# An attention block with quantised feed forward: the bf16 high part of q and k is written straight from PSUM

## The chip, the cores and the metric

The kernel runs on one core of a Trainium2 chip. The core has five engines with instruction streams of their own: TensorE (PE in the profile) for matrix products into PSUM, VectorE (DVE), ScalarE (ACT), GpSimd (POOL) and SyncE (SP), which here only starts DMA transfers. They run side by side and wait for one another through semaphores. Loading TensorE's weights is shown apart, as PEld. The metric is the device time of one execution, in microseconds (us).

## The reference

Sixteen sequences of 256 tokens of width 128 go through one transformer layer: an attention with 16 heads of width 8 whose weights come from distances, a feed forward on int8 values, and a layer norm behind each. Cut to what is computed:

```
def _shepards_mha(Q, K, V):
    q2 = jnp.sum(Q * Q, axis=-1, keepdims=True)
    k2 = jnp.sum(K * K, axis=-1, keepdims=True)
    sq = q2 + jnp.swapaxes(k2, -1, -2) - 2.0 * jnp.einsum('bhqd,bhkd->bhqk', Q, K)
    dist = jnp.sqrt(jnp.maximum(sq, 0.0))
    W = (SHEP_EPS + dist) ** (-SHEP_P)
    W = W / (SHEP_EPS + jnp.sum(W, axis=-1, keepdims=True))
    return jnp.einsum('bhqk,bhkd->bhqd', W, V)

Xn = (X - mu) / jnp.sqrt(var + LN_EPS)
P = jnp.einsum('btd,ed->bte', Xn, W_in) + b_in        # split into Q, K, V, G for 16 heads
O = G * A                                             # A = _shepards_mha(Q, K, V)
attn = X + jnp.einsum('btd,ed->bte', O, W_out) + b_out
x = _layernorm(X + attn)

q_lhs = jnp.clip(jnp.round(lhs / lhs_scale), -127, 127).astype(jnp.int8)   # lhs = x, a scale for each row
acc = jax.lax.dot_general(q_lhs, q_rhs, ..., preferred_element_type=jnp.int32)
x = _layernorm(x + acc.astype(jnp.float32) * lhs_scale * rhs_scale)
```

## The kernel before, in words

**Batches and steps.** A batch is one sequence. Two batches (GB = 2) form a group, eight groups (NG = 8) are worked off in eight steps s = 0 to 7, and a tail finishes what is open. The steps overlap: in step s the distances and weights of group s are computed, the projections of group s+1 are made, the values of groups s-2 and s-1 are weighed, and feed forward runs for group s-3. A call such as `project_qk(s + 1, 1)` names a group and one of its two batches.

**A batch's way through one PSUM bank, `pm`.** Everything in this list uses `pm`, one after the other. PE transposes the normalised x (`x_transpose`), ACT copies it out (`evict_xT`, into xnT), PE projects q and k (`project_qk`, 128x512 in fp32), ACT evicts them twice (`qk_evict`: Square into `squares`, Copy into `rest`), PE adds the squares of each head (`head_sums`), DVE copies the sums, 48 partitions by 256, beside q and k in `rest` (`evict_head_sums`), PE projects v and g (`project_vg`), and ACT, for some early batches DVE, evicts them into `vg_stage` (`evict_vg`).

**The split.** The distances are wanted nearly in fp32 but computed with bf16 products, so q, k and the head sums, 128x768 in `rest`, are split into three bf16 levels in `parts` (`parts_sb` in the rows): level 0 is the value rounded to bf16, level 1 the rest rounded, level 2 the rest of that. `split` does this on POOL with two casts and two subtracts; DVE does it for batch 0 (`split_first_batch`). SP stores the levels and sums to DRAM (`send`) and reads them back laid out as operands (`fetch`, into qop and kop, counted by `parts_out` and `op_in`).

**Distances and weights.** For each pair of heads PE makes squared distances in one of two buffers (`distances`, sq_ps0 and sq_ps1), and DVE clamps them into `wts` in SBUF (`clamps`, eight pieces for a batch). ACT takes the logarithm of four pairs at a time (`ln`, a 128x4096 piece) and then a sigmoid (`sig`), between which its function table has to be loaded anew. POOL squares the result in halves (`square`, a few of them DVE and ACT), and PE multiplies by v (`weigh`, into av_ps).

**Behind the attention.** The sums are evicted (`evict_sums`), transposed to token order (`tokens_first`), divided and multiplied by g (`gate`), transposed (`o_transpose`), projected (`project_out`), normalised (`first_statistics`, `variance`, `inverses`, `normalise_sum`), quantised (`row_scales`, `quantise`, `q_transpose`, `clip`, `feed_forward`), scaled and added (`scale_product`, `second_sum`) and normalised again (`normalise_out`, `negative_bias`). These use a second PSUM bank, `fm`, one after the other.

**What sets the order.** Each engine's order is written out by hand: a function `step(s)` for each engine lists its calls, with cases for s = 0, s = 1 and the others. An engine does not start an instruction before the one ahead of it is through, so a wait holds up all that is listed behind it. The 11 stretches of Ln and 11 of Sigmoid on ACT need a table load each.

The names that the change touches: `send`, `fetch` and the order of SP; `split` and the order of POOL; `qk_evict` and the order of ACT; the order of PE; `evict_head_sums`, `split_first_batch` and the order of DVE. The semaphore `values_ok` counts q and k in `rest`, `sums_ok` the head sums there, `split_ok` finished splits, `sq_ok` clamps.

## Time and profile before

| | |
|---|---|
| three runs | 394.61, 390.9, 395.27 us (median 394.61) |
| the profiled execution | 393.13 us, of which the span of the trace is 391.2 |
| busy PE, PEld | 299.2, 159.2 us |
| busy DVE, ACT, POOL | 302.2, 316.8, 316.3 us |
| chain that ended last | DVE 23%, PE 22%, POOL 21%, ACT 12%, DMA 9%, issue 8%, SP's queue 4% |

The durations come from one profiled execution, by the hardware profiler. Times are in us from the start of the span, unless ns is written. An engine is busy while an instruction of its own runs; waits, issue and branches are not counted. The chain that ended last is followed back from the last instruction to what released each piece. PEclk is the clock that was granted to TensorE, as a share of 2.4 GHz. Names such as `wts<-sq_ps` are output and input; x4 counts instructions; L493 is line 493 of the kernel. In a list by time, "[2.15 <-ACT vg_stage L296]" says that the engine was idle for 2.15 us ahead of the row, and what released it.

### The profile page before, as it was taken

How to read it: one execution, taken by the hardware profiler on the slowest of the kernel's cores; microseconds unless marked ns; L12 is line 12 of the kernel's file. 1: busy time of each engine (PE TensorE's matmuls, PEld its weight loads, DVE VectorE, ACT ScalarE, POOL GpSimd, SP SyncE). 2: the span in 40 equal slices, each digit the busy share in tenths (PEclk: the TensorE clock that was granted, in tenths of full speed). 3: DMA queues.
4: the chain of work that ended last, by engine and by line, in shares of the span. 5: the costliest groups of instructions: out<-in, count | busy, mean ns of one | idle time of the engine just before them, and what ended most of it. 6: DMA issues, size and time to landing. Idle time of an engine off the chain costs nothing.

```text
span 391.2 us, 6014 instructions
## 1 busy us (share of the span) xinstructions
PE 299.2 (76%) x2216; PEld 159.2 (41%) x2216; DVE 302.2 (77%) x691; ACT 316.8 (81%) x234; POOL 316.3 (81%) x165
## 2 busy tenths in 40 slices
PE   1487989985987978988878877869798778639850
PEld 0133444443343544544434534444445344424430
DVE  6585567567586689968995799659958996896986
ACT  1322789999978898799999999998889999996603
POOL 5408999999897999789999999999889986493400
PEclk9999999999597997898999999987979958957965
DMA  7233567738551825065516651585146560000001
GB/s 208 74 113 95 165 204 228 206 84 191 129 138 54 223 89 152 3 189 162 151 39 178 177 147 39 160 186 143 52 137 148 149 163 2 27 28 0 10 19 54
DMA packets 35510, 46.13 MB, mean 118 GB/s; under 512 B 2719, under 2 KB 27555, under 8 KB 33104
## 3 DMA queue, kind: packets, MB, share of 16 engines
q1 hardware_dynamic: 34954, 45.50, 42.1%
q8 instruction: 17, 0.28, 0.3%
q10 hardware_dynamic: 528, 0.26, 0.2%
q14 instruction: 11, 0.09, 0.1%
HBM read 30.54 MB, written 15.20 MB: 117 GB/s over the span
## 4 chain that ended last, share of the span: by engine, by line
DVE 23%; PE 22%; POOL 21%; ACT 12%; DMA 9%; issue 8%; SPq 4%; ACTq 0%; DVEq 0%
POOL wts L493 13%; DVE wts L1031 7%; DMA kop<-parts 7%; PE av_ps L808 6%; ACT wts L634 5%; SPq L390 3%; PE sq_ps L785 3%; POOL rest L513 3%; POOL parts_sb L516 3%; POOL parts_sb L510 3%; PE pm L745 2%; ACT wts L629 2%; DMA sums<-parts_sb 2%; DVE y L1084 2%; PE fm L837 2%
## 5 line engine op out<-in xcount | busy, mean ns | idle before, releaser
L493 POOL TENSOR_TENSOR wts<-wts 128x2048 f32<-128x2048 f32 x59 | 211.7, 3614 | 17.8 <-ACT wts L634 17.8
L1031 DVE TENSOR_SCALAR wts<-sq_ps 128x1024 f32<-128x1024 f32 x128 | 150.9, 1213 | 31.0 <-PE sq_ps L785 30.5
L629 ACT ACTIVATE wts<-wts 128x4096 f32<-128x4096 f32 x32 | 114.8, 3612 | 8.5 <-DVE wts L1031 8.4
L634 ACT ACTIVATE wts<-wts 128x4096 f32<-128x4096 f32 x32 | 114.8, 3617 | 0.1
L785 PE MATMUL sq_ps<-qop,kop 78*128 78x256 bf16 x512 | 86.1, 314 | 25.9 <-DVE wts L1031 14.3
L808 PE MATMUL av_ps<-wts,vg 128*9 128x256 f32 x960 | 70.4, 444 | 4.3 <-DVE wts L1102 2.7
L785 PEld LDWEIGHTS sq_ps<-qop,kop 78*128 78x128 bf16 x512 | 49.3, 109 | 58.5 <-DVE wts L1031 25.1
L808 PEld LDWEIGHTS av_ps<-wts,vg 128*9 128x9 f32 x960 | 26.0, 101 | 39.3 <-issue 21.5
L510 POOL CAST parts_sb<-rest 128x768 bf16<-128x768 f32 x30 | 24.7, 825 | 21.1 <-DVE rest L1012 20.1
L299 DVE COPY avs<-av_ps 128x1024 f32<-128x1024 f32 x14 | 17.1, 1218 | 22.9 <-PE av_ps L808 22.9
L765 PE MATMUL pm<-w_vg,xnT 128*128 128x256 f32 x64 | 27.2, 515 | 3.1 <-DVE rest L1012 3.1
L745 PE MATMUL pm<-xnT,w_qk 128*128 128x256 f32 x64 | 27.9, 526 | 1.5 <-ACT xnT L296 1.5
L513 POOL TENSOR_TENSOR rest<-rest,parts_sb 128x768 f32<-128x768 f32 x15 | 24.7, 1647 | 1.2
L516 POOL TENSOR_TENSOR parts_sb<-rest,parts_sb 128x768 bf16<-128x768 f32 x15 | 24.7, 1645 | 1.2
L726 PE MATMUL av_ps<-ident,avs 128*128 128x128 f32 x120 | 18.6, 306 | 7.8 <-DVE avs L299 7.2
L726 PE MATMUL pm<-ident,xin 128*128 128x128 f32 x32 | 8.0, 341 | 15.8 <-ACT xin L578 7.6
L594 ACT ACTIVATE squares<-pm 128x512 f32<-128x512 f32 x16 | 9.4, 587 | 13.2 <-PE pm L746 13.2
L726 PEld LDWEIGHTS av_ps<-ident,avs 128*128 128x128 f32 x120 | 15.5, 158 | 10.6 <-DVE avs L299 9.6
L497 POOL TENSOR_SCALAR wts<-wts,mv,std 128x128 f32<-128x128 f32 x24 | 18.7, 800 | 0.0
L755 PE MATMUL pm<-squares,head_sel 128*16 128x256 f32 x64 | 12.4, 473 | 7.6 <-ACT rest L595 7.6
L296 ACT ACTIVATE vg_stage<-pm 128x128 f32<-128x128 f32 (+1 forms) x30 | 7.1, 310 | 10.4 <-PE pm L766 10.4
L765 PEld LDWEIGHTS pm<-w_vg,xnT 128*128 128x128 f32 x64 | 11.7, 229 | 9.4 <-DVE rest L1012 6.6
(166 smaller groups left out, 384.4 us busy)
## 6 DMA issues: line engine op xcount, KB each, us to landing
qop<-parts SPq DMA_DIRECT2D x15, 576.0 KB
kop<-parts SPq DMA_DIRECT2D x45, 192.0 KB
parts<-parts_sb SPq DMA_DIRECT2D x32, 192.0 KB, 2.3
vg<-vg_stage SPq DMA_DIRECT2D x16, 272.0 KB, 2.2
vg<-vg SPq DMA_DIRECT2D x8, 544.0 KB, 8.4
xres<-in_L_attn_X SPq DMA_DIRECT2D x8, 256.0 KB, 3.0
out<-z SPq DMA_DIRECT2D x7, 256.0 KB, 2.3
xin<-xn SPq DMA_DIRECT2D x12, 128.0 KB, 7.0
```

Source lines behind the costliest of these rows:

```text
L493: nc.gpsimd.tensor_tensor(a, a, a, ALU.mult).then_inc(w_pool, 1)
L510: nc.gpsimd.tensor_copy(parts[:, l, :], rest[:, :]).then_inc(split_step, 1)
L513: nc.gpsimd.tensor_tensor(rest[:, :], rest[:, :], parts[:, l, :], ALU.subtract).then_inc(split_step, 1)
L516: nc.gpsimd.tensor_tensor(parts[:, l + 1, :], rest[:, :], parts[:, l, :], ALU.subtract).then_inc(split_ok, 1)
L629: nc.scalar.activation(a, a, ACT.Ln, scale=LN_SCALE).then_inc(ln_ok, 1)
L634: nc.scalar.activation(a, a, ACT.Sigmoid, scale=-0.5, bias=SIG_BIAS).then_inc(sig_ok, 1)
L726: return nc.tensor.transpose(dst, src, idn)
L745: nc.tensor.matmul(a, w_qk[:, side, :], xnT[:, :], start=True, stop=False)
L765: nc.tensor.matmul(a, xnT[:, n * PART:(n + 1) * PART], wv, start=True, stop=False)
L785: last = nc.tensor.matmul(sq_ps[p % 2][:, c:c + T], kop[b][:, h * T + n * PART:h * T + (n + 1) * PART], qop[b][:, h * T:(h + 1) * T], star ...
L808: last = nc.tensor.matmul(w.av[32 * j:32 * j + VW, c, :], vg[u][:, b * TT + kt, h * VW:(h + 1) * VW], wts[u][:, at:at + T], start=(kt == 0 ...
L1031: nc.vector.tensor_scalar(wts[u][:, at:at + PAIR], sq_ps[p % 2][:, :], SQ_FLOOR, None, ALU.max).then_inc(sq_ok, 1)
```

## The change

ACT's second eviction of q and k no longer copies fp32 into `rest`. It writes the bf16 high part straight into level 0 of `parts` and counts `high_ok`. A new function on DVE, `subtract_high`, subtracts that level from the fp32 values that still stand in `pm`, writes the difference to `rest` and counts `values_ok`, for which `head_sums` waits. So ACT now has to wait until the stores of the last batch have read `parts` (`parts_out`), and DVE until the last split has read `rest` (`split_ok`). The split of POOL, and that of DVE for batch 0, does its first cast and its first subtract for the head sums only.

```
@@ POOL
             def split(g):
 
                 pool.wait_ge(sums_ok, g + 1)
+                pool.wait_ge(values_ok, g + 1)
                 pool.wait_ge(parts_out, 16 * STORES * g)
-                for l in range(LEVELS - 1):
-                    nc.gpsimd.tensor_copy(parts[:, l, :], rest[:, :]).then_inc(split_step, 1)
-                    pool.wait_ge(split_step, (g - 1) * SPLIT_STEPS + 2 * l + 1)
-                    if l < LEVELS - 2:
-                        nc.gpsimd.tensor_tensor(rest[:, :], rest[:, :], parts[:, l, :], ALU.subtract).then_inc(split_step, 1)
-                        pool.wait_ge(split_step, (g - 1) * SPLIT_STEPS + 2 * l + 2)
-                    else:
-                        nc.gpsimd.tensor_tensor(parts[:, l + 1, :], rest[:, :], parts[:, l, :], ALU.subtract).then_inc(split_ok, 1)
+                sums = slice(VALS, VALS + T)
+                nc.gpsimd.tensor_copy(parts[0:HEADSUM, 0, sums], rest[0:HEADSUM, sums]).then_inc(split_step, 1)
+                pool.wait_ge(split_step, (g - 1) * SPLIT_STEPS + 1)
+                nc.gpsimd.tensor_tensor(rest[0:HEADSUM, sums], rest[0:HEADSUM, sums], parts[0:HEADSUM, 0, sums],
+                                        ALU.subtract).then_inc(split_step, 1)
+                pool.wait_ge(split_step, (g - 1) * SPLIT_STEPS + 2)
+                nc.gpsimd.tensor_copy(parts[:, 1, :], rest[:, :]).then_inc(split_step, 1)
+                pool.wait_ge(split_step, g * SPLIT_STEPS)
+                nc.gpsimd.tensor_tensor(parts[:, 2, :], rest[:, :], parts[:, 1, :], ALU.subtract).then_inc(split_ok, 1)
@@ ACT, qk_evict
                 if not is_first(g):
-                    act.wait_ge(split_ok, g)
+                    act.wait_ge(parts_out, 16 * STORES * g)
                 nc.scalar.activation(squares[:, :, :], pm_qk, ACT.Square)
-                nc.scalar.activation(rest[:, 0:VALS], pm[:, 0:VALS], ACT.Copy).then_inc(values_ok, 1)
+                nc.scalar.activation(parts[:, 0, 0:VALS], pm[:, 0:VALS], ACT.Copy).then_inc(high_ok, 1)
@@ ACT, the order of steps 2 to 7
                     ln(4 * s - 2)
+                    if p:
+                        evict_xT(act, by_scalar, s + 1, 0)
                     ln(4 * s - 1)
                     if p:
-                        evict_xT(act, by_scalar, s + 1, 0)
-                    ln(4 * s)
+                        qk_evict(s + 1, 0)
                     if s >= 4:
                         normalise_out(s - 4, F_MAIN[s % 2], s - 3)
-                    if p:
-                        qk_evict(s + 1, 0)
+                    ln(4 * s)
                     ln(4 * s + 1)
-                    sig(4 * s - 2)
                     if p and 2 * s + 2 not in VECTOR_VG:
                         evict_vg(act, by_scalar, s + 1, 0)
+                    sig(4 * s - 2)
...
@@ DVE
+            def subtract_high(t, b):
+                g = t * GB + b
+                dve.wait_ge(high_ok, g + 1)
+                if not is_first(g):
+                    dve.wait_ge(split_ok, g)
+                nc.vector.tensor_tensor(rest[:, 0:VALS], pm[:, 0:VALS], parts[:, 0, 0:VALS], ALU.subtract).then_inc(values_ok, 1)
+
             def evict_head_sums(t, b):
                 g = t * GB + b
                 dve.wait_ge(sums_mm, g + 1)
-                if not is_first(g):
-                    dve.wait_ge(split_ok, g)
```

The rest of the change is in the orders of all engines. On SP loads of x, of the residual and the stores of normalised x change places with sends and fetches. On POOL, in step 0, two pieces of the normalisation and a square go ahead of the splits. On DVE `subtract_high` stands at most two clamps ahead of `evict_head_sums`, the eviction of the sums is one clamp earlier, and `inverses` and `normalise_sum` keep their place behind the first clamp. In the tail a square, an eviction of the sums, `normalise_out` and `variance` stand earlier on DVE, and on PE `o_transpose` and `project_out` of the last batch go ahead of one `feed_forward`.

ACT in step 4, from its first Ln to its first sigmoid; xnT is the eviction of xT, z normalise_out, wts1 and wts0 with 128x4096 are Ln (L629, after L630) and sigmoid (L634, after L635). Before:

```order
L629 ACTIVATE wts1<-wts1 128x4096 x2
L296 ACTIVATE xnT<-pm 128x256
L629 ACTIVATE wts0<-wts0 128x4096
L600 ACTIVATE z<-z,small 128x128 x4
L594 ACTIVATE squares<-pm 128x512
L595 ACTIVATE rest<-pm 128x512
L629 ACTIVATE wts0<-wts0 128x4096
L634 ACT_TABLE_LOAD
L634 ACTIVATE wts1<-wts1 128x4096
L296 ACTIVATE vg_stage0<-pm 128x16x8 x2
L296 ACTIVATE vg_stage0<-pm 128x2x128
```

The same stretch of ACT now:

```order
L630 ACTIVATE wts1<-wts1 128x4096
L296 ACTIVATE xnT<-pm 128x256
L630 ACTIVATE wts1<-wts1 128x4096
L595 ACTIVATE squares<-pm 128x512
L596 ACTIVATE parts_sb<-pm 128x512
L601 ACTIVATE z<-z,small 128x128 x4
L630 ACTIVATE wts0<-wts0 128x4096 x2
L296 ACTIVATE vg_stage0<-pm 128x16x8 x2
L296 ACTIVATE vg_stage0<-pm 128x2x128
L635 ACT_TABLE_LOAD
L635 ACTIVATE wts1<-wts1 128x4096
```

The eviction of xT went ahead of the second Ln, those of q and k ahead of normalise_out and the third Ln, and that of vg ahead of the first sigmoid.

PE in the second half of step 4, from the weighing of the step before to the projection of the second batch; ident,xin1 is x_transpose, av_ps a weighing. Before:

```order
L726 MATMUL fm<-ident,o 128x128 x4
L785 MATMUL sq_ps0<-qop1,kop1 128x256 x4
L808 MATMUL av_ps<-wts1,vg1 9x256 x16
L726 MATMUL pm<-ident,xin1 128x128 x2
L808 MATMUL av_ps<-wts1,vg1 9x256 x16
L745 MATMUL pm<-xnT,w_qk 128x256
L746 MATMUL pm<-ones,bias 128x256
```

And now:

```order
L727 MATMUL pm<-ident,xin1 128x128 x2
L852 MATMUL fm<-rhs_q,qb 128x128 x4
L786 MATMUL sq_ps0<-qop1,kop1 128x256 x4
L727 MATMUL fm<-ident,o 128x128 x4
L809 MATMUL av_ps<-wts1,vg1 9x256 x32
L786 MATMUL sq_ps1<-qop1,kop1 128x256 x4
L746 MATMUL pm<-xnT,w_qk 128x256
L747 MATMUL pm<-ones,bias 128x256
```

The transposition stood between the two halves of the weighing and now stands ahead of feed forward (L852), o_transpose (fm<-ident,o) and the whole weighing, with the projection behind all of them.

ACT in step 0, from the first eviction of xT; the names are as above. Before:

```order
L296 ACTIVATE xnT<-pm 128x256
L594 ACTIVATE squares<-pm 128x512
L595 ACTIVATE rest<-pm 128x512
L629 ACT_TABLE_LOAD
L629 ACTIVATE wts0<-wts0 128x4096
L634 ACT_TABLE_LOAD
L634 ACTIVATE wts0<-wts0 128x4096
L296 ACTIVATE xnT<-pm 128x256
L629 ACT_TABLE_LOAD
L629 ACTIVATE wts0<-wts0 128x4096
L594 ACTIVATE squares<-pm 128x512
L595 ACTIVATE rest<-pm 128x512
```

And now:

```order
L296 ACTIVATE xnT<-pm 128x256
L630 ACT_TABLE_LOAD
L630 ACTIVATE wts0<-wts0 128x4096
L595 ACTIVATE squares<-pm 128x512
L596 ACTIVATE parts_sb<-pm 128x512
L635 ACT_TABLE_LOAD
L635 ACTIVATE wts0<-wts0 128x4096
L630 ACT_TABLE_LOAD
L630 ACTIVATE wts0<-wts0 128x4096
L296 ACTIVATE xnT<-pm 128x256
L595 ACTIVATE squares<-pm 128x512
L596 ACTIVATE parts_sb<-pm 128x512
```

ln(0) went ahead of the first batch's evictions of q and k, and the second batch's eviction of xT went behind ln(1).

## Rows read from the trace of the kernel before

**Rows 1.** The page, part 1: busy time, share of the span, instructions.

```profile
PE 299.2 (76%) x2216; PEld 159.2 (41%) x2216; DVE 302.2 (77%) x691; ACT 316.8 (81%) x234; POOL 316.3 (81%) x165
```

**Rows 2.** Stretches: us; PE, PEld, DVE, ACT, POOL busy (instructions), PEclk, DMA share, GB/s.

```profile
101.08:142.09 41.01, 36.57 (x275) 19.23 (x274) 27.25 (x48) 35.15 (x18) 38.25 (x19) 0.83 0.47 128
142.09:183.40 41.31, 34.10 (x279) 19.24 (x279) 34.89 (x73) 36.57 (x25) 37.90 (x16) 0.91 0.43 122
183.40:222.28 38.88, 31.31 (x277) 17.66 (x275) 32.65 (x70) 37.88 (x29) 38.43 (x18) 0.96 0.50 135
222.28:261.44 39.16, 30.01 (x273) 16.82 (x271) 33.14 (x70) 37.99 (x30) 38.44 (x18) 1.00 0.49 128
261.44:303.64 42.20, 36.58 (x284) 19.70 (x284) 33.57 (x71) 38.10 (x30) 39.18 (x19) 0.84 0.46 126
...
339.20:391.20 52.00, 27.37 (x248) 15.63 (x240) 42.15 (x141) 29.19 (x32) 17.27 (x5) 0.70 0.07 21
```

**Rows 3.** Chain of waits in order of time, steps 5 and 6: start, us, what.

```profile
247.04 3.54 DMA sums<-parts_sb
...
253.63 9.20 DMA kop<-parts
...
262.88 1.05 PE sq_ps L785 x4
```

**Rows 4.** Groups by line and shape, POOL: busy us, mean ns, idle before.

```profile
L510 POOL CAST parts_sb<-rest 128x768 bf16<-128x768 f32 x30 | 24.7, 825 | 21.1 <-DVE rest L1012 20.1
L513 POOL TENSOR_TENSOR rest<-rest,parts_sb 128x768 f32<-128x768 f32 x15 | 24.7, 1647 | 1.2
...
L475 POOL MEMSET rest<- 128x256 f32 x1 | 0.3, 302 | 0.0
```

**Rows 5.** Groups by line and shape, DVE.

```profile
L1031 DVE TENSOR_SCALAR wts<-sq_ps 128x1024 f32<-128x1024 f32 x128 | 150.9, 1213 | 31.0 <-PE sq_ps L785 30.5
...
L1134 DVE TENSOR_TENSOR z<-fm,y 128x512 f32<-128x512 f32 x7 | 4.8, 687 | 0.2
```

**Rows 6.** ACT in order of time, step 4: start, us, instruction, idle before.

```profile
195.50 1.64 ACT L600 ACTIVATE z<-z,small 128x128 f32<-128x128 f32 x4
...
206.44 0.70 ACT L296 ACTIVATE vg_stage<-pm 128x128 f32<-128x128 f32 x3
```

**Rows 7.** PE in order of time, step 4.

```profile
203.22 1.91 PE L808 MATMUL av_ps<-wts,vg 128*9 128x256 f32 x32
207.28 0.41 PE L726 MATMUL pm<-ident,xin 128*128 128x128 f32 x2 [2.15 <-ACT vg_stage L296]
...
209.47 0.70 PE L745 MATMUL pm<-xnT,w_qk 128*128 128x256 f32 x2
...
211.15 1.05 PE L785 MATMUL sq_ps<-qop,kop 78*128 78x256 bf16 x8
...
214.16 0.49 PE L837 MATMUL fm<-xres,ident 128*128 128x128 f32 x2
...
217.36 1.05 PE L785 MATMUL sq_ps<-qop,kop 78*128 78x256 bf16 x8
```

**Rows 8.** ACT in order of time, steps 0 and 1.

```profile
55.31 3.62 ACT L629 ACTIVATE wts<-wts 128x4096 f32<-128x4096 f32 x1
...
66.15 3.62 ACT L629 ACTIVATE wts<-wts 128x4096 f32<-128x4096 f32 x1
```

**Rows 9.** PE in order of time, step 0: project_qk of batch 3.

```profile
54.23 1.06 PE L745 MATMUL pm<-xnT,w_qk 128*128 128x256 f32 x2
```

**Rows 10.** DVE in order of time, steps 4 and 7.

```profile
199.64 1.12 DVE L1128 SCALAR_TENSOR_TENSOR fm<-fm,small,rhs_b 128x128 f32<-128x128 f32 x4
...
304.61 1.36 DVE L1084 TENSOR_SCALAR y<-fm,small 128x128 f32<-128x128 f32 x4
```

**Rows 11.** The tail: DVE in order of time, and a piece of the chain.

```profile
346.87 1.21 DVE L299 COPY avs<-av_ps 128x1024 f32<-128x1024 f32 x1
...
369.43 1.00 DVE z L1094 x4
```

More of the change, by code:

```diff
@@ L857, in step @@
                 if s == 0:
+                    distances(s, 0, 0, 3)
                     x_transpose(s + 1, 0)
-                    distances(s, 0, 0, 3)
+                    distances(s, 0, 3, 4)
+                    project_qk(s + 1, 0)
+                    distances(s, 0, 4, 5)
+                    head_sums(s + 1, 0)
+                    distances(s, 0, 5, 6)
+                    project_vg(s + 1, 0)
+                    distances(s, 0, 6, 8)
+                    distances(s, 1, 0, 2)
+                    x_transpose(s + 1, 1)
@@ L860, in step @@
+                    distances(s, 1, 2, 4)
+                    project_qk(s + 1, 1)
+                    distances(s, 1, 4, 7)
+                    head_sums(s + 1, 1)
+                    distances(s, 1, 7, 8)
+                    project_vg(s + 1, 1)
+                elif s == 1:
+                    distances(s, 0, 0, 1)
+                    x_transpose(s + 1, 0)
+                    distances(s, 0, 1, 3)
                     project_qk(s + 1, 0)
                     distances(s, 0, 3, 4)
-                    head_sums(s + 1, 0)
@@ L1177, in step @@
                         m2 = normalise_sum(part_2)
[L1178 to L1180 removed]
+                    clamps(s, 0, 1, 5)
+                    evict_sums(dve, by_vector, s - 2, 1, A_MAIN[1])
+                    clamps(s, 0, 5, 6)
                     if f:
@@ L1313, in _ @@
             m_a = statistics(F_MAIN[1], 1)
+            after(m_a)
+            variance(F_MAIN[1], 1, last_var)
             gate(NG - 1, 0, A_LAST[0])
@@ L1316, in _ @@
             m_b = first_statistics(NG - 2, F_MAIN[0])
-            after(m_a)
-            variance(F_MAIN[1], 1, last_var)
+            m_a = inverse(F_MAIN[1], 1, 1)
             after(m_b)
             variance(F_MAIN[0], 0, last_var)
+            after(m_a)
+            normalise_out(F_MAIN[1])
             m_c = first_statistics(NG - 1, F_LAST[0])
             m_b = inverse(F_MAIN[0], 0, 2)
-            after(m_b)
-            m_b = normalise_sum(F_MAIN[0])
-            m_a = inverse(F_MAIN[1], 1, 1)
             after(m_c)
@@ L1328, in _ @@
             after(m_b)
+            m_b = normalise_sum(F_MAIN[0])
+            m_c = inverse(F_LAST[0], 0, 3)
+            after(m_b)
             m_b = row_scales(F_MAIN[0])
-            after(m_a)
-            normalise_out(F_MAIN[1])
             after(m_b)
@@ L1381, in _ @@
             variance(F_LAST[1], 1, last_var)
+            after(m_c)
+            negative_bias(F_LAST[0])
             m_d = inverse(F_LAST[1], 1, 7)
```

211 lines of the change are left out of this document (103 added, 108 removed).

## The prediction, made before the changed kernel had run

> **What bounds the kernel now.** I read the busy times first [rows 1]: PE 76%, DVE 77%, ACT and POOL 81% each. No engine is the bound over the whole span, so these totals decide nothing and the stages have to be read one by one. The view by stretches [rows 2] cuts the span at the first Ln table load of each step. In steps 2 to 6 ACT works for 35.2 to 38.1 us and POOL for 37.9 to 39.2. Steps 4 and 5 take 38.88 and 39.16 us with 37.88 and 37.99 of ACT and 38.43 and 38.44 of POOL: there two engines are almost always busy at once. Steps 2, 3 and 6 take 41.01, 41.31 and 42.20, and in each ACT has 4 to 6 us of waits.
>
> The chain of waits says what the waits are. In step 6 [rows 3] it runs through the 3.54 us DMA that stores the head sums and the 9.20 us DMA that fetches kop, and only then does PE start its distances, at 262.88. The reader is to see that a split on POOL has 13 us of transfers behind it: whatever POOL does earlier moves them earlier. The tail has 17.27 us of POOL in 52.00 and 42.15 of DVE: it is a chain of short work on DVE and PE.
>
> **The sum is made against the profiled execution's own 393.13 us**, which is 1.48 us, 0.4%, under the median of 394.61.
>
> **POOL's split becomes shorter.** Before, a split is two casts of 128x768 at 0.825 and two subtracts at 1.65 [rows 4]: 4.95 us. Its first cast and first subtract shrink from 128x768 to 48x256. No row has such a small operation on POOL except a 128x256 memset of 0.302 [rows 4], near a third of 0.825. In proportion to the columns the pair costs 0.3 and 0.55, with the issue between them 1.0. Bounds: 0.6 for the pair (two memsets) and 2.47 (a fixed cost decides, no saving). I take 1.0, so 3.5 for a split, 1.45 less, 15 times: 22 us less work on POOL. None of it goes straight into the time: in steps 4 and 5 POOL falls from 38.4 to some 35.5, and ACT's 38.0 stays. The gain has a floor there.
>
> **The subtract goes to DVE and into the chain of pm.** DVE gets 16 subtracts of 128x512 with one operand in PSUM. The nearest row is z<-fm,y [rows 5], of the same shape and with the same kind of operand: 0.687, so 11 us in all and 1.4 a step on an engine that is busy for 27 to 35 of 41 [rows 2]. ACT's two evictions keep their sizes, the second writes bf16; I leave its price. What the subtract costs depends on where it stands: project_qk, ACT's evictions, the subtract, the head sums, their eviction and project_vg use the bank pm one after the other. Before, the head sums waited for ACT alone; now for the subtract behind it, 0.69 and a handover of 0.1, 1.6 per step. If DVE is inside a clamp of 1.21 [rows 5] then, up to 2.0 a batch and 4.0 a step. I take 1.6, inside the sum for a step below; behind the subtract on DVE only the next clamp is queued.
>
> A rule stands against hiding it: the Trainium skill, PSUM — Partial Sum Buffer, section "PSUM bank collisions raise a hardware error", says that two engines may not touch one bank in the same 32 partitions at once. The trace agrees: PE starts its next use of pm at 207.28, 0.14 behind the eviction of vg [rows 6, 7].
>
> ACT also waits now until the last batch's parts are stored, where it waited for the split. A store takes some 3.5 us [rows 3], the split ends 1.45 earlier, and the next eviction is half a step, some 19 us, away: nothing. SP's moved loads carry no new bytes; load_normalised now stands behind an operand fetch, and its tile is wanted half a step later: nothing, 2 us at the most where the fetch is late.
>
> **The start.** ln(0) goes ahead of a qk eviction that waits for PE. But the eviction of xT for batch 3 moves from ahead of ln(1) to behind it, so project_qk for that batch no longer hides beside that Ln. Before, ln(1) and ln(2) start at 55.31 and 66.15 [rows 8], 10.84 apart. Now ACT also has between them the eviction of xT with two handovers, some 0.5, and the wait for project_qk. At full clock project_qk takes 1.68 (209.47 to 211.15) [rows 7]; in this place a first piece takes 1.06 for 0.70 [rows 7, 9], so 2.6. ln(2) starts **3.1 later**, and from there on ACT is the busy engine. Bounds: 0 (ln(1) itself starts earlier by as much, since ln(0) does) and 4.
>
> **Steps 2 and 3.** ACT has 35.15 and 36.57 us of work and waits for 5.9 and 4.7 [rows 2]. x is transposed earlier in the new order and POOL reaches its squares sooner; I take half of the waits as gone, since PE's clock is 0.83 and 0.91 there: 38.5 and 39.6, **-2.5 and -1.7**. Bounds: all of them, or none.
>
> **Steps 4 to 6.** The new order ties one ring through pm. ACT evicts vg of the next step's first batch; then PE can transpose x of the second. Behind that PE now has feed forward, distances, o_transpose, both weighings and distances, all ahead of project_qk; before, a weighing of 1.91 lay ahead of the transposition, beside ACT's work, and feed forward and o_transpose too [rows 7]. At full clock:
> - x_transpose 0.4 and a handover 0.1; feed forward 0.4, the scale product on DVE 1.12 [rows 10], the second sum 0.69 and a handover 0.1, since fm is one bank; o_transpose 0.6; weighings 2 x 1.91; distances 0.55; project_qk 1.7 [rows 7]: 9.5.
> - Distances, a clamp, distances, 2.8; project_out 3.2 (214.16 to 217.36) [rows 7]; distances and head sums 1.1; their eviction 0.5; project_vg 1.7, as project_qk: 9.3.
> - In the next step distances and a clamp, 1.8; inverses and normalise_sum on DVE ahead of the other clamps, 1.36 [rows 10] and 0.3; two clamps of 1.21 [rows 5], distances, a weighing of 1.91 and project_qk: 7.1. Together 10.6.
> - ACT: two evictions 1.0, normalise_out 1.64 [rows 6], two Ln of 3.6 [rows 8], the eviction of vg 0.70 [rows 6], a handover: 10.6.
>
> The sum is 40.0; ACT's own work is 38.0; the larger holds. Steps 4 and 5: **+1.1 and +0.8**. In step 6 the late fetch [rows 3] goes, since its split ends earlier, but the clock was 0.84 there [rows 2]: 41.0, **-1.2**. Each term that lies beside another takes the ring down towards 38.0; a low clock lengthens it, as 20 us of it are PE.
>
> **The tail.** A normalise_out of 1.00 leaves the chain at 369.43 [rows 11]; an eviction of the sums, 1.21 [rows 11], goes ahead of row_scales, and the last o_transpose ahead of a feed forward, of which I count half a microsecond: **-1.5**. Bounds 0 and -3. Step 7 has no next batch, and I leave it.
>
> Sum: 3.1 - 2.5 - 1.7 + 1.1 + 0.8 - 1.2 - 1.5 = -1.9, so 391.2 us, 0.9% under the median.
>
> **The rivals.** A is the forecast, 388 to 395 with the bounds of the start and of steps 2 and 3 half used. Chance 0.42.
>
> B, the ring does not close. For it: PE was free for 7 to 9 us in steps 4 and 5 [rows 2], room to run ahead, and POOL is no longer level with ACT. Then steps 2 to 6 run at ACT's work with next to no waits, 38.2 each: 191.0 for 202.6, -11.6; with the start and the tail -10.0, about 383.5. Against it: ACT's order is fixed, so any wait at an eviction is lost for good. 0.27.
>
> C, slower: the ring closes at the low clock. One place decides, project_qk behind weighings behind o_transpose behind the scale product: PE stands still for DVE there and then does long pieces that ACT waits for. Before, the granted clock was 0.84 in step 6, where PE had waited for kop, and 1.00 in step 5 [rows 2, 3]. The 20 us of PE in the ring would cost 10 us a step if all ran at the low level (1.06 for 0.70 [rows 7, 9]); a quarter of it is 2.5 a step, 42 in steps 3 to 6, so 391.2 + 8 = 399. It decides from a mean of 42 us over these steps. The Trainium skill, TensorE: Matmul & The Clock Gate, Part 1, has the low clock as the state into which an idle TensorE falls back; step 6 agrees, though step 5 had 9 us of idle time in short pieces and kept 1.00 [rows 2]. 0.20.
>
> D, the small operations on POOL cost as much as the large ones. Then a split stays near 5 us, begins behind the subtract, 0.8 later per batch, and kop is late by some 1 us in each of six steps, as it was in step 6 [rows 3]: 397. For it, that no row has the shape. 0.06. What remains, 0.05, is an order that waits where I do not see it.
>
> **Numbers.** 1% is 3.9 us, about what a measurement of this kernel can tell from no change: faster is under 390.7, slower over 398.6. B and 0.18 of A lie under: 0.45. Most of C and a little of D and of the rest lie over: 0.17. Same: 0.38. The range reaches from 382.5 (B with a part of the start free) to 400 (C), and leaves 0.2 out.
>
> **What would show it.** Right: a cast of 0.3 and a subtract of 0.6 on POOL; ln(2) at 68 to 70 us; steps 4 and 5 of 40, ACT waiting some 2 us in them for PE at an eviction of xT or qk, POOL waiting for sigmoids. B: steps of 38 to 38.5 without waits of ACT. C: steps over 42 with a granted clock under 0.85 in steps 4 and 5. D: a 48x256 cast of 0.8. All of it is wrong if ACT's work is not 38 us a step any more, if the bf16 eviction takes another time than the fp32 one, or if DVE becomes the bound.

## The result, and the profile after

The changed kernel takes 404.46 us (median of four runs, 401.18 to 405.13), before 394.94 beside it: a ratio of 1.026, 95% interval [1.021, 1.031]. Forecast were 391.2 us and a range of 382.5 to 400. A few executions of some kernels below fell into a slower state, over 1.5% above the kernel's fastest; the times given here are medians without them. The profiled execution took 405.13 us with a span of 403.2. Its busy times, against [rows 1]:

```profile
PE 302.0 (75%) x2216; PEld 160.4 (40%) x2216; DVE 315.1 (78%) x707; ACT 316.2 (78%) x234; POOL 293.2 (73%) x165
```

POOL lost 23 us of work and DVE got 13, for 22 and 11 summed; ACT's work is the same. The span grew by 12.0 us, so ACT waits that much longer. Where these waits lie is in the stretches cut as in [rows 2] (us; PE, PEld, DVE, ACT, POOL busy; PEclk; DMA share; GB/s), here steps 1 to 7 and the tail:

```profile
67.38:106.20 38.82, 32.16 (x190) 15.76 (x192) 25.66 (x35) 36.44 (x18) 28.59 (x15) 0.86 0.57 157
106.20:145.95 39.75, 35.27 (x276) 18.42 (x268) 29.30 (x52) 35.03 (x18) 33.48 (x18) 0.84 0.52 127
145.95:187.30 41.35, 34.44 (x296) 19.03 (x292) 35.58 (x73) 36.44 (x26) 36.22 (x17) 0.88 0.47 121
187.30:228.70 41.40, 33.49 (x284) 18.53 (x276) 34.74 (x73) 37.86 (x30) 35.69 (x18) 0.88 0.51 127
228.70:269.95 41.25, 33.27 (x284) 18.42 (x276) 34.72 (x73) 37.93 (x29) 35.76 (x18) 0.88 0.46 128
269.95:310.96 41.01, 33.96 (x280) 19.02 (x276) 34.67 (x73) 37.86 (x30) 35.63 (x18) 0.88 0.47 126
310.96:350.51 39.55, 26.80 (x272) 15.52 (x260) 32.14 (x69) 33.97 (x17) 29.24 (x10) 0.83 0.32 84
350.51:403.20 52.69, 27.85 (x248) 16.06 (x240) 43.59 (x140) 29.13 (x32) 15.31 (x5) 0.70 0.07 21
```

| stretch | before | after | forecast of the difference | measured |
|---|---|---|---|---|
| to ln(2) | 64.85 | 67.38 | +3.1 | +2.5 |
| step 1 | 36.23 | 38.82 | 0 | +2.6 |
| step 2 | 41.01 | 39.75 | -2.5 | -1.3 |
| step 3 | 41.31 | 41.35 | -1.7 | 0.0 |
| steps 4, 5 | 38.88, 39.16 | 41.40, 41.25 | +1.1, +0.8 | +2.5, +2.1 |
| step 6 | 42.20 | 41.01 | -1.2 | -1.2 |
| step 7 | 35.56 | 39.55 | 0 | +4.0 |
| tail | 52.00 | 52.69 | -1.5 | +0.7 |

Three places read from this trace. First step 4, ACT and then PE in order of time (start, us, instruction, idle before and its releaser), to set against [rows 6, 7]:

```profile
205.69 0.70 ACT L296 ACTIVATE vg_stage<-pm 128x128 f32<-128x128 f32 x3
...
211.48 3.61 ACT L635 ACTIVATE wts<-wts 128x4096 f32<-128x4096 f32 x1
218.37 0.60 ACT L595 ACTIVATE squares<-pm 128x512 f32<-128x512 f32 x1 [3.28 <-PE pm L747]
```

```profile
206.53 0.66 PE L727 MATMUL pm<-ident,xin 128*128 128x128 f32 x2 [1.52 <-ACT vg_stage L296]
...
209.66 1.09 PE L727 MATMUL fm<-ident,o 128*128 128x128 f32 x4 [1.19 <-DVE z L1148]
210.68 5.62 PE L809 MATMUL av_ps<-wts,vg 128*9 128x256 f32 x64
...
216.69 0.60 PE L746 MATMUL pm<-xnT,w_qk 128*128 128x256 f32 x2
```

From the end of ACT's eviction of vg (206.39) to the release of its next eviction (218.37) PE needs 12.0 us; ACT has 8.7 of its own work in between and waits for the other 3.28. The two weighings take 5.62 for the 3.82 of [rows 7], x_transpose 0.66 for 0.41: PE has stood still for kop (2.17 us, up to 203.55), for ACT (1.52) and for the second sum (1.19), and from the second of these waits on it works at the lower of its two clock levels, 1.2 GHz. The stretch from the eviction of vg on, and the same of the kernel before (columns as above):

```profile
206.39:212.00 5.61, 4.28 (x30) 2.54 (x34) 4.31 (x8) 5.59 (x4) 3.74 (x4) 0.50 0.24 71
```

```profile
206.44:212.00 5.56, 4.71 (x48) 2.52 (x49) 2.31 (x7) 4.97 (x8) 5.56 (x3) 1.00 0.72 210
```

The one wait of 2.15 there in the kernel before left the clock at 1.00.

Second, step 1: PE waits for the load of x for the second batch, and then ACT for the clamps. SP issued that load behind a fetch before the change too, at 75.08, and PE came to it at 86.85. Now SP issues it at 78.93 and PE, whose transposition was moved ahead of distances and half of a weighing, comes to it at 83.14. Of the 7.6 us of lead that are gone, 6.2 are PE's, counted from the start of the step. Before:

```profile
75.08 0.45 SPq L346 DMA_DIRECT2D xin<-xn  x1
```

```profile
87.24 0.41 PE L726 MATMUL pm<-ident,xin 128*128 128x128 f32 x2 [0.39 <-DVE vg_stage L299]
```

And now, SP, PE and ACT:

```profile
78.93 0.92 SPq L346 DMA_DIRECT2D xin<-xn  x2
```

```profile
86.82 0.69 PE L727 MATMUL pm<-ident,xin 128*128 128x128 f32 x2 [3.68 <-DMA xin<-xn]
...
89.66 3.62 ACT L630 ACTIVATE wts<-wts 128x4096 f32<-128x4096 f32 x1 [1.73 <-DVE wts L1045]
```

Third, step 7: PE waits 7.17 us for the last operands, where it waited 0.62 before, and q_transpose, feed forward and all behind them wait too, since they were moved behind these distances; at its end ACT stands for 5.51.

```profile
328.01 1.03 PE L786 MATMUL sq_ps<-qop,kop 78*128 78x256 bf16 x4 [7.17 <-DMA kop<-parts]
...
330.12 0.63 PE L852 MATMUL fm<-rhs_q,qb 128*128 128x128 bf16 x4
...
350.19 0.21 ACT L608 ACTIVATE small<-small 128x4 f32<-128x4 f32 x1 [5.51 <-DVE small L1075]
```

### The profile page after: what moved, and what is told of

Its sections match the earlier page's. It is cut to its first block, busy times and chain, and to the rows that moved or that the text cites. A ratio compares the mean times of both kernels' runs of the same rounds, so it can differ in the third digit from the quotient of the medians.

```text
span 403.2 us, 6030 instructions
## 1 busy us (share of the span) xinstructions
PE 302.0 (75%) x2216; PEld 160.4 (40%) x2216; DVE 315.1 (78%) x707; ACT 316.2 (78%) x234; POOL 293.2 (73%) x165
## 4 chain that ended last, share of the span: by engine, by line
PE 39%; DVE 25%; DMA 12%; ACT 8%; issue 7%; POOL 5%; SPq 5%; ACTq 0%; DVEq 0%; POOLq 0%
PE av_ps L809 11%; DVE wts L1045 8%; DMA kop<-parts 7%; PE sq_ps L786 7%; PE pm L766 3%; PE pm L746 3%; SPq L390 3%; PE fm L838 2%; DMA sums<-parts_sb 2%; DMA xin<-xn 2%; PE fm L727 2%; ACT wts L630 2%; ACT wts L635 2%; POOL parts_sb L517 2%; DVE fm L1142 1%
## 5 line engine op out<-in xcount | busy, mean ns | idle before, releaser
L630 ACT ACTIVATE wts<-wts 128x4096 f32<-128x4096 f32 x32 | 114.9, 3612 | 4.9 <-DVE wts L1045 4.8
L635 ACT ACTIVATE wts<-wts 128x4096 f32<-128x4096 f32 x32 | 114.7, 3614 | 0.1
L786 PE MATMUL sq_ps<-qop,kop 78*128 78x256 bf16 x512 | 89.6, 314 | 31.2 <-DMA kop<-parts 17.4
L809 PE MATMUL av_ps<-wts,vg 128*9 128x256 f32 x960 | 74.2, 469 | 3.2 <-DVE wts L1116 1.6
L786 PEld LDWEIGHTS sq_ps<-qop,kop 78*128 78x128 bf16 x512 | 47.7, 109 | 64.4 <-DVE wts L1045 26.0
L809 PEld LDWEIGHTS av_ps<-wts,vg 128*9 128x9 f32 x960 | 27.8, 107 | 43.9 <-issue 29.2
L510 POOL CAST parts_sb<-rest 48x256 bf16<-48x256 f32 x15 | 5.8, 390 | 36.1 <-DVE rest L1025 36.1
L746 PE MATMUL pm<-xnT,w_qk 128*128 128x256 f32 x64 | 26.1, 496 | 1.0 <-ACT xnT L296 1.0
L727 PE MATMUL pm<-ident,xin 128*128 128x128 f32 x32 | 9.3, 384 | 18.2 <-ACT xin L579 8.0
L727 PE MATMUL av_ps<-ident,avs 128*128 128x128 f32 x120 | 16.7, 284 | 5.0 <-DVE avs L299 4.6
L1020 DVE TENSOR_TENSOR rest<-pm,parts_sb 128x512 f32<-128x512 f32 x16 | 10.8, 678 | 9.3 <-ACT parts_sb L596 9.3
L727 PEld LDWEIGHTS av_ps<-ident,avs 128*128 128x128 f32 x120 | 14.1, 147 | 6.4 <-DVE avs L299 5.7
```

Of the source, the lines that this page charges most:

```text
L630: nc.scalar.activation(a, a, ACT.Ln, scale=LN_SCALE).then_inc(ln_ok, 1)
L635: nc.scalar.activation(a, a, ACT.Sigmoid, scale=-0.5, bias=SIG_BIAS).then_inc(sig_ok, 1)
L727: return nc.tensor.transpose(dst, src, idn)
L746: nc.tensor.matmul(a, w_qk[:, side, :], xnT[:, :], start=True, stop=False)
L786: last = nc.tensor.matmul(sq_ps[p % 2][:, c:c + T], kop[b][:, h * T + n * PART:h * T + (n + 1) * PART], qop[b][:, h * T:(h + 1) * T], star ...
L809: last = nc.tensor.matmul(w.av[32 * j:32 * j + VW, c, :], vg[u][:, b * TT + kt, h * VW:(h + 1) * VW], wts[u][:, at:at + T], start=(kt == 0 ...
```

## Experiments: the split or the orders

Two theories: S, the subtract in the chain of pm costs the time; O, the new orders cost it. The first two runs do one half of the change each.

**Old orders, new split.** Edit: the kernel before with the split, ACT's bf16 level and the subtract of the change; on DVE:

```
                     clamps(s, 0, 6, 8)
+                    if p:
+                        subtract_high(s + 1, 0)
                     if f:
                         clip(s - 3, part_2)
...
-                    clamps(s, 1, 3, 6)
+                    clamps(s, 1, 3, 5)
+                    if p:
+                        subtract_high(s + 1, 1)
+                    clamps(s, 1, 5, 6)
```

> The engines' orders of before, with the new split alone (ACT writes the bf16 level, DVE subtracts at most one clamp or one gate ahead of its eviction of the head sums, POOL does the small first pair). Theory O (the orders cost the time: the projection of the second batch behind both weighings, and project_out with gate ahead of the eviction of the head sums): 389 to 396 us, steps 4 and 5 at 38 to 40, since POOL loses 22 us of work and the subtract adds 0.7 per batch. Theory S (the subtract in the chain of pm costs it): 401 to 406 us, with steps of 41 here too.

Measured: 407.69 us, 1.038 [1.031, 1.046]. Theory O, as put, falls: the split alone costs 13 to 15 us.

**New orders, old split.** Edit: the change with the old `split`, `qk_evict`, `evict_head_sums` and `split_first_batch`, without `subtract_high`.

> The engines' new orders with the old split: no subtract on DVE, four 128x768 operations on POOL. Theory O: 403 to 408 us, no better than the change, steps 4 and 5 at 41 or more, and POOL at 38 a step. Theory S: 391 to 397 us, as before, since the chain of pm is short again.

Measured: 413.55 us, 1.051 [1.046, 1.056]. Theory S, as put, falls too: the new orders alone cost 19 us. Each half is worse than both together.

**The subtract on other data.** Edit, in both orders:

```
-                nc.vector.tensor_tensor(rest[:, 0:VALS], pm[:, 0:VALS], parts[:, 0, 0:VALS], ALU.subtract)...
+                nc.vector.tensor_tensor(two(rest[:, 0:VALS]), (w_qk, repeated twice), two(parts[:, 0, 0:VALS]), ALU.subtract)...
-                pe.wait_ge(values_ok, g + 1)
+                pe.wait_ge(high_ok, g + 1)
```

So the lower levels hold no rest of q and k.

> The old orders with the new split, but DVE subtracts the high part from a weight tile in SBUF and not from pm, and the head sums wait for ACT alone: the same instructions on all engines, but the subtract is no longer a link of the chain through pm (what is left out: q and k in the lower levels, so the output is not the reference's). Theory S (it is the subtract's place in the chain: PE waited 25.9 us for it, 16 times, with the old orders): 410 falls to 390 to 397 us, the waits of PE's head sums for DVE are gone. Rival W (the work that DVE got, or the eviction into bf16 and its longer wait for the stores): 404 to 410.

> The change with the subtract out of the chain in the same way. With the new orders PE waited for the subtract for 9.0 us in 9 places. Theory S: it falls by about as much as PE waited, to 395 to 399 us. If the new orders cost time of their own (the projection behind both weighings, feed forward behind the late operands): 401 to 405, the steps stay over 41 us.

Measured: 402.27 (old orders) and 418.97 us (new). Neither says much on the chain, since the subtract itself took another time. Of the run with the old orders, DVE and POOL in order of time:

```profile
178.06 1.78 DVE L1017 TENSOR_TENSOR rest<-w_qk,parts_sb 128x512 f32<-128x512 f32 x1
200.99 2.61 DVE L1017 TENSOR_TENSOR rest<-w_qk,parts_sb 128x512 f32<-128x512 f32 x1 [0.31 <-ACT parts_sb L597]
```

```profile
175.69 3.60 POOL L493 TENSOR_TENSOR wts<-wts 128x2048 f32<-128x2048 f32 x1 [2.03 <-ACT wts L636]
...
188.78 14.28 POOL L493 TENSOR_TENSOR wts<-wts 128x2048 f32<-128x2048 f32 x4
```

The first ends at 179.84, 0.55 behind the end of POOL's square at 179.29; the second at 203.60, 0.54 behind 203.06. With two operands in SBUF the subtract stood until POOL's instruction was through; with one in PSUM, in the change, it takes 0.678 on the mean of 16 (0.657 to 0.693), also beside POOL's squares.

**The subtract left out.** Edit, in both orders: `subtract_high` and its calls are gone, and `head_sums` and `split` wait for `high_ok`; the lower levels hold no rest of q and k.

> The old orders with the new split, the subtract on DVE left out altogether and the head sums released by ACT (so the lower levels hold no rest of q and k). The two runs with the subtract on SBUF operands could not tell its place from its work, since it took 1.73 and 2.17 us there and not 0.68. Theory S (place and work of the subtract make the new split cost 16 us with the old orders): 410 falls to 390 to 396. Rival W (ACT's wait for the stores, its bf16 output, the small operations of POOL): 402 to 410 stays.

> The change with the subtract left out in the same way. PE waited for it for 9.0 us in 9 places. Theory S: 394 to 399 us. Theory O (the new orders are made for the subtract and have waits of their own, as the run of the new orders with the old split had): 400 to 405, steps 4 and 5 over 40.5 us.

Measured: 385.9 us with the old orders, 0.980 [0.973, 0.986], and 402.5 with the new, 1.020 [1.013, 1.026]. In one table, medians in us:

| | old split | new split | new split without the subtract |
|---|---|---|---|
| old orders | 394.9 | 407.7 | 385.9 |
| new orders | 413.6 | 404.5 | 402.5 |

With the old orders the subtract costs 22 us, twice its 11 us of work. The page's busy times with it and without it, and the wait of PE's head sums (engine, what waited, for what: us in total, times, longest):

```profile
PE 317.3 (77%) x2216; PEld 168.0 (41%) x2216; DVE 311.4 (76%) x707; ACT 316.6 (77%) x234; POOL 295.6 (72%) x165
```

```profile
PE 296.3 (77%) x2216; PEld 158.2 (41%) x2216; DVE 301.3 (78%) x691; ACT 316.3 (82%) x234; POOL 295.4 (77%) x165
```

```profile
PE pm L757 <- DVE rest L1014: 25.9, 16, 3.5
```

```profile
PE pm L757 <- ACT parts_sb L597: 8.0, 7, 2.9
```

PE's head sums stand for 18 us more with the subtract, but other waits of PE shrink: its idle time in all is 93.6 us for 87.7. The other 21 of the 27 us between these two traces are longer busy time of the same 2216 instructions, at a mean granted clock of 0.793 with the subtract and 0.897 without. How much of the time the clock makes is not shown: other executions with the subtract took 407.05 us at 0.802 and 407.69 at 0.863.

With the new orders the subtract is worth 2 us, which these runs can't tell from nothing, and none of them in steps 4 to 6. Step 4 without it, columns as above:

```profile
185.72:227.07 41.35, 33.91 (x284) 18.88 (x276) 33.53 (x71) 37.86 (x30) 35.71 (x18) 0.88 0.52 128
```

41.35 for 41.40. The new orders hide the subtract there, and set these steps by themselves.

**The subtract done twice**, in the new orders; edit: a second `tensor_tensor` of the same operands ahead of the one that counts `values_ok`.

> The change with each subtract done twice, one behind the other, before it releases the head sums: 0.7 us more on DVE and in the chain of pm, 14 times behind the start. If every one of them is a link of what sets the end: 9 to 11 us more, 414. If only one of each step's two is: 5 us, 409. If the cover by other work holds: 404 to 406.

Measured: 417.59 us, 13 more, over every forecast. The cover is thin: 0.7 a batch hides, 1.4 does not everywhere. In its trace, of 412.46 us, step 2 takes 42.22 for 39.75 and step 5 43.89 for 41.25, but steps 4 and 6 stay at 41.44 and 41.35.

## Experiments: what the new orders wait for

**Step 1.** Edit, on SP in step 1:

```
+                    load_normalised(s + 1, 1)
                     load_residual(s - 1)
                     load_values(s - 1)
                     send(s * GB + 1, 1)
                     fetch(s * GB + 1, s * (GB * PAIRS), operand_moves(s * GB + 1, 1), op_in[1])
-                    load_normalised(s + 1, 1)
```

> The change, but in step 1 SP loads x of the second batch ahead of the stores and the fetch and not behind them. In the change PE waited 3.68 us for that load, and ACT behind it 0.51 and 1.73 us, in a step of 38.82 us that took 36.23 before. If the load's place is the cause of step 1: PE's wait is gone, step 1 takes 36.4 to 37.2, the total 401.5 to 403.5. If ACT's waits for the clamps stay without it, or step 2 waits longer in turn: 404 to 405.

Measured: 401.29 us, 1.021 [1.015, 1.027]. Step 1 runs from 67.31 to 103.54, 36.23 as before the change, and PE's wait is gone: the wait for the load makes step 1 longer. Its size is not fixed. In traces of other runs that leave step 1 as the change has it, PE waits 1.26 us there and the step takes 36.22 (the run with more work on PE, below), or 3.86 and 39.10 (the one with feed forward ahead of the wait in step 7). How much of the total's fall of 3.2 us is the step's 2.6 can't be said: step 7, which the edit does not touch, also takes another time in this trace, 36.75 for 39.55.

**The weighing beside o_transpose.** Edit, on PE:

```
-                    o_transpose(s - 2, part_1)
                     weigh(s - 1, 0, 0, 2, A_MAIN[0])
+                    o_transpose(s - 2, part_1)
                     weigh(s - 1, 0, 2, 4, A_MAIN[0])
```

> The change, but PE does the first half of the weighing ahead of o_transpose, in the 1.2 us in which it waits for the second sum. If PE's path from the transposition of x to the projection of the second batch sets steps 3 to 6 (ACT waits 3.0 to 3.7 us there): 1.0 to 1.5 us less in each of four steps, 399 to 401. If what follows the weighing sets them (its sums, gate, the deviations, as the run with the projection between the weighings makes likely): 403 to 405.

Measured: 399.81 us, 4.7 under the change, as forecast. PE, then ACT in order of time:

```profile
207.74 2.80 PE L809 MATMUL av_ps<-wts,vg 128*9 128x256 f32 x32
...
211.06 1.91 PE L809 MATMUL av_ps<-wts,vg 128*9 128x256 f32 x32
```

```profile
215.04 0.60 ACT L595 ACTIVATE squares<-pm 128x512 f32<-128x512 f32 x1 [0.60 <-PE pm L747]
...
236.35 0.60 ACT L595 ACTIVATE squares<-pm 128x512 f32<-128x512 f32 x1 [2.29 <-PE pm L747]
```

The second half is back at 1.91, ACT's wait of 3.28 falls to 0.60, and step 4 takes 38.72 for 41.40. But step 5 still takes 40.96: ACT now waits 2.29 at the first batch's eviction.

**The projection between the weighings.** Edit, on PE:

```
                     weigh(s - 1, 0, 0, 2, A_MAIN[0])
+                    if p:
+                        project_qk(s + 1, 1)
                     weigh(s - 1, 0, 2, 4, A_MAIN[0])
                     distances(s, 1, 3, 4)
-                    if p:
-                        project_qk(s + 1, 1)
```

> The change, but PE projects q and k of the second batch between the two halves of the weighing. If that projection behind 5.4 us of weighing is what ACT waits for (theory O, its first half): the waits of 3.0 to 3.7 us of ACT ahead of the second eviction of q and k in steps 3 to 6 fall under 1, these steps take 38.5 to 39.5 instead of 41.0 to 41.4, total 394 to 398. If the rest of the step (project_out, gate, the eviction of the sums behind the longer weighing) sets it: the wait moves to another place and the total stays at 402 to 405.

Measured: 416.61 us, 12 over the change. ACT in the second half of step 4:

```profile
219.88 0.60 ACT L595 ACTIVATE squares<-pm 128x512 f32<-128x512 f32 x1 [0.52 <-PE pm L747]
...
234.49 0.20 ACT L608 ACTIVATE small<-small 128x4 f32<-128x4 f32 x1 [5.21 <-DVE small L1075]
```

The wait that was aimed at went from 3.28 to 0.52. One of 5.21 came at the deviations, which wait for DVE's statistics. In PE's order these stand behind project_out and so behind the second half of the weighing, which the projection made later; that this is the whole chain was not tried.

**Half of the weighing ahead of x_transpose, and both ahead of o_transpose.** Edit: `weigh(s - 1, 0, 0, 2)` moved ahead of `x_transpose(s + 1, 1)`; in the second run `weigh(s - 1, 0, 2, 4)` ahead of `o_transpose(s - 2)` too.

> The change, but the first half of the weighing goes ahead of the transposition of x for the second batch, where PE waited 1.5 to 3.2 us for ACT in steps 4 to 6. If PE's path between ACT's eviction of vg and its second eviction of q and k sets the steps: 2 to 3 us of that path are gone, ACT's waits there fall under 1.5 us, 394 to 399. If the gain of the run with half of the weighing ahead of o_transpose (399.8) came from the filled wait alone: no better than that, 399 to 402.

> As the run above, and the second half of the weighing ahead of o_transpose too, so that feed forward and its scale product have 1.9 us of weighing beside them and o_transpose is the last piece ahead of the projection. Path theory: another 1 us per step, 391 to 396, as ACT's wait at the second eviction is gone and only the rest of the step remains. Rival: the wait moves to the first batch's eviction of q and k or to the deviations, 397 to 401.

Measured: the four runs of the first spread from 396.15 to 404.28 us, across the forecasts of both theories, and decide nothing. The second took 405.95, over both. What its rival said of the waits is seen in its trace: ACT waits 4.94 us at the first batch's eviction in step 4 and 5.03 at the deviations in step 3, where the change has 0.18 and nothing.

**The head sums first.** Edit: `head_sums(s + 1, 1)` ahead of `project_out`, `evict_head_sums(s + 1, 1)` ahead of `gate(s - 1, 0)`.

> The change, but the second batch's head sums go ahead of project_out on PE and their eviction ahead of gate on DVE, as before the change. If the operands of the next step are late because of these two (theory O, its second half): the split of the second batch ends some 4 us earlier in its step, the waits of PE for kop (17.4 us in all, 7.2 in step 7) fall by more than half, step 7 falls from 39.5 towards 36, total 398 to 401. If the chain through project_vg sets the steps whatever the split does: steps 4 and 5 stay 41.4 and the total stays within 1.5 us of 404.5.

Measured: 406.81 us, which neither forecast has. PE's waits for kop fall from 17.4 to 11.2 us and step 7 to 38.53, but step 4 takes 44.60.

**Feed forward ahead of the wait in step 7.** Edit, for the last step alone: `q_transpose` and `feed_forward` ahead of `distances(s, 1, 0, 1)`, `scale_product` and `second_sum` ahead of its clamp.

> The change, but in step 7 alone q_transpose and feed forward go ahead of the distances that wait for the last operands, on DVE the scale product too. If step 7's 39.55 us for 35.56 come from feed forward behind that wait: step 7 falls by 2 to 3 us, the total to 401.5 to 403. If the late operands alone do it: within 1 us of 404.5.

Measured: 404.7 us, so no difference in the total that these runs show. In its trace step 7 takes 37.04 for 39.55 and the tail 53.48 for 52.69. That can't be put down to the edit: in the run with the load of x moved, whose step 7 and tail have the orders of the change, they take 36.75 and 53.37, with a wait of 4.95 for kop for 7.17. What feed forward behind the wait costs is not shown.

**Four of these orders together**: the last run's, the load of x, half of the weighing ahead of o_transpose, and in step 0 the eviction of xT ahead of ln(1).

> The change with four orders mended together: in step 0 the eviction of xT of batch 3 ahead of ln(1), with PE's transposition one stretch earlier; in step 1 the load of x ahead of the fetch on SP; the first half of the weighing ahead of o_transpose (which alone gave 399.8); in step 7 q_transpose and feed forward ahead of the wait for the last operands. Read by stages: ln(2) 1 to 3 us earlier (68.67 in the change), step 1 from 38.8 to 36.5 or so, step 7 from 39.5 to 37.5; total 394 to 397. Rival: what a stage gains is given back by the next wait, as ACT and the chain of pm reach it sooner: 398 to 400.

Measured: 402.02 us, no better than the weighing alone, and over the rival's 398 to 400 too. The gains do not add up; which of the four takes back the others' gain was not told apart.

**More work on PE.** Edit: a function `weigh_extra`, the matmuls of `weigh` without its counts, done ahead of the transposition:

```
                     if p:
+                        weigh_extra(s - 1, 0, 0, 2, A_MAIN[0])
                         x_transpose(s + 1, 1)
```

> The change with more work on PE: ahead of the transposition of x, where it waits for ACT, it does the first half of the weighing once more (the real weighing behind it overwrites it), some 1.9 us at full clock in each of steps 2 to 6. Theory K (the pieces behind that wait are long because the granted clock has fallen in it: weighing 5.4 us for 3.8, x_transpose 0.66 for 0.41): the weighing behind it takes 3.8 to 4.2 us and the total falls to 398 to 403 in spite of more work. Rival: without a shorter clock the extra work moves the transposition of x later or is neutral, 405 to 412.

Measured: 406.02 us, 1.6 over the change, which these runs can't tell from nothing, with 160 more matmuls and PE busy for 311.0 us for 302.0. Step 5, PE:

```profile
247.77 3.49 PE L826 MATMUL av_ps<-wts,vg 128*9 128x256 f32 x32 [0.74 <-issue]
251.19 0.44 PE L727 MATMUL pm<-ident,xin 128*128 128x128 f32 x2
...
254.45 5.29 PE L809 MATMUL av_ps<-wts,vg 128*9 128x256 f32 x64
```

Right behind the extra work x_transpose is short (0.44 for 0.66), but the weighing behind the wait for the second sum still takes 5.29. Theory K, with its 3.8 to 4.2, falls for a filler in this place; the total is in the rival's range. Step 5 takes 41.22 us for 41.25 with the extra work, but step 4 takes 44.20 for 41.40: it is not free everywhere.

## Experiments: the old orders with the subtract earlier

Edit to the old orders with the new split: `subtract_high(s + 1, 0)` behind `clamps(s, 0, 6, 7)`, and `subtract_high(s + 1, 1)` behind `clamps(s, 1, 3, 4)`, each one clamp earlier; in the second run ACT also evicts q and k of the first batch ahead of `normalise_out`.

> The old orders with the new split as in the first run (410.3), but the subtracts stand one clamp earlier on DVE, so that each comes as soon as ACT has written the high part. In the first run PE's head sums waited 25.9 us for them, and PE was busy for 317.3 us where the same instructions took 296.3 without the subtract. If those waits and the clock that falls in them are the 23 us: PE's waits fall by 8 to 14 us, its busy time to 303 to 310, the total to 396 to 403. If the clamp that is put behind the subtract costs as much (PE waits for clamps in its place): 408 to 412.

> As the run above, and ACT evicts q and k of the first batch ahead of normalise_out, 1.6 us earlier, from step 4 on. If the same holds: another 2 to 5 us, 392 to 400, so about the time before the change or a little under it. If normalise_out behind it delays the next Ln by as much as it gains: as the run above, within 1.5 us.

Measured: 401.53 us (1.022 [1.017, 1.027]) and 399.67 us (1.015 [1.009, 1.022]), from 407.69 (1.038 [1.031, 1.046]). Busy times and PE's wait, first and second run:

```profile
PE 310.0 (77%) x2216; PEld 164.3 (41%) x2216; DVE 311.1 (77%) x707; ACT 316.8 (79%) x234; POOL 295.2 (74%) x165
```

```profile
PE 298.9 (75%) x2216; PEld 159.3 (40%) x2216; DVE 310.7 (78%) x707; ACT 316.9 (80%) x234; POOL 295.4 (74%) x165
```

```profile
PE pm L757 <- DVE rest L1014: 16.8, 11, 2.5
```

```profile
PE pm L757 <- DVE rest L1014: 13.5, 9, 3.4
```

One clamp of 1.2 us on DVE ahead of each subtract decided some 6 us; the further 2 of the second run are within what these runs can tell from nothing. PE's busy time falls with its waits. The second run is 4.8 us under the change, but still over the kernel before; no version that was run with the whole computation beats that.

## Why the prediction was wrong

Of the span, 13.9 us were missed: 6.6 in steps 1 and 7, 3.0 in steps 2 and 3, 2.7 in steps 4 and 5 and 2.2 in the tail, less 0.6 at the start. No single step of the prediction carries it; the largest is step 7, at 4.0.

- **What bounds the kernel** was read rightly: no engine by its sum. Steps 4 to 6 stand at ACT's 37.9 plus a wait, as their rows show.
- **POOL's split**: cast 0.390, subtract 0.664, 3.52 in all, as forecast (3.5).

```profile
L510 POOL CAST parts_sb<-rest 48x256 bf16<-48x256 f32 x15 | 5.8, 390 | 36.1 <-DVE rest L1025 36.1
L512 POOL TENSOR_TENSOR rest<-rest,parts_sb 48x256 f32<-48x256 f32 x15 | 10.0, 664 | 1.2
```

  That none of it reaches the time was wrong in general: with the old orders and no subtract the new split is worth some 8 us (385.9). Rival D is out.
- **The subtract**: its duration (0.687 forecast, 0.678 measured) was right, its price of 1.6 us a step was not. In the new orders it costs nothing in steps 4 to 6. In the old ones it costs some 1.5 a batch, which the bound of 2.0 for a busy DVE held. The rule on the bank did not keep it from being hidden: between the second batch's projection at 216.69 and its head sums at 224.35 PE works in other banks.
- **The start**: +2.5 for +3.1, and that near only by luck. The loads of ln(1) and ln(2) lie 16.91 apart, 6.1 more than before, where 3.1 more were summed; ln(1) comes 3.55 earlier, which stood only in the bound. Without the subtract the new orders reach ln(2)'s load at 65.61, so 0.8 of the 2.5 is the orders' and 1.8 the subtract's.
- **Steps 1 and 7** were summed at nothing. "its tile is wanted half a step later: nothing, 2 us at the most" is the sentence that failed for step 1. In that step the load had stood behind a fetch before too; PE now wants the tile 4.2 us behind the issue, not 12, and waits 3.68. The run that issues the load ahead of the fetch has no wait and 36.23. "Step 7 has no next batch, and I leave it" failed since the step's own operands come late, 7.17 us of PE's time for 0.62; why they are late, and what feed forward behind them adds, stays open.
- **Steps 2 and 3**: half of the waits were taken as gone, and half of 5.9 and 4.7 would be 2.9 and 2.4, not the 2.5 and 1.7 that were summed; 1.3 and 0.0 us went. Waits of an engine are not a stock from which a share can be taken: each has a releaser, and that was to be named.
- **The ring of steps 4 to 6**: the place was right, ACT waits there for PE, and 41.2 was measured for 40.0. The loop that closes is shorter than the one summed: ACT's own 37.9 plus what PE's 12.0 exceed ACT's 8.7. PE's part was put at 9.5 at full clock; it took 2.5 more, 1.8 of them in the weighing. That is rival C's place, and its low clock: 0.50 from 206.39 to 212.00. But it adds 1.3 us a step and not 2 to 2.5, and C's own sign, steps over 42 at a granted clock under 0.85, did not come (41.3 at 0.88). C had a chance of 0.20. That PE's path there sets step 4 is shown by the run with the weighing ahead of o_transpose, where it takes 38.72; in step 5 the same edit gains 0.3.

The Trainium skill, TensorE: Matmul & The Clock Gate, section "HAM oscillation — how this bites in real kernels", tells of waits for data behind which TensorE starts again at the low clock. Step 4 of the change agrees, at 0.50 behind two waits; the one wait of 2.15 in the kernel before, at 1.00, shows that not every wait of this length does it.

- **The tail**: +0.7 for -1.5. No run took it apart. In the other traces with the new tail it takes 51.5 to 53.5 us, in those with the old one 51.6 to 52.1, so the saving shows in none beyond that spread.
- What this leaves open: why the first batch's eviction waits in steps 5 and 6 once the second's does not. Five orders of PE in the second half of a step gave some 399 to 416.6 us, and in the traces of the four new ones a wait went and another came. I read this as several loops within 2 us of each other; the loops behind the new waits were not followed round.

## What to carry to other kernels

Where four engines are each busy for three quarters of the time, price a new link by the loop that it stands in: name the wait's releaser and follow it once round until it comes back to the same engine, at the durations that the engine has behind a wait and not at its best ones. A link's place in its engine's order can cost more than its work: one clamp earlier was 6 us, the same subtract in other orders 22 us or 2. And an instruction that is moved earlier can overtake a transfer that kept its place: ask when the transfer is issued, what is ahead of it, and when it is now wanted.

## What the runs showed of the hardware

A subtract of 128x512 on DVE took 0.678 us with one operand in PSUM, and with both in SBUF up to 3.87 while POOL squared (1.731 on the mean of 16), in the cases looked at ending some 0.55 behind the end of POOL's instruction. The Trainium skill, SBUF — State Buffer, section "SBUF: two separate sides", has it that such an instruction and one of GpSimd hold a shared port in turn, each for its whole length; the trace agrees.

On POOL a cast of 48x256 took 0.390 and one of 128x768 0.825, a subtract 0.664 and 1.647: per column 0.85 and 1.92 ns above a fixed 0.17 us (estimates from these four rows, if the number of partitions makes no difference, which they can't tell).

TensorE's time for the same work depends on what it waits for: 296 to 317 us of busy time for the same 2216 instructions in two traces with the old orders, at a mean granted clock of 0.897 and 0.793 of 2.4 GHz. The total does not follow that clock alone, as the executions at 0.802 and 0.863 show.
